# Stacks copied within SBUF in place of a trip through HBM, and 57 products without a reader on TensorE

## The chip, the cores and the metric

The kernel runs on all 8 cores of one Trainium2 chip. Each core does the same work on its own eighth of the batch, and no core talks to another. The time of an execution is that of the slowest core, in microseconds (us) on the device. The names of the engines in the profile are PE (TensorE), DVE (VectorE), ACT (ScalarE), POOL (GpSimd) and SP (SyncE, which here issues nearly all transfers).

## What is computed

Two layers over x of shape 64 x 128 x 256, with a second sequence ctx of the same shape. Each layer is a cross attention with 16 heads of 16 channels and then a feed-forward part; a layer norm stands ahead of each (four in all, called s = 0 to 3), and each part is added to x. Cut to what matters, in plain form:

```
q, k, v = norm(x) @ wq + bq, ctx @ wk + bk, ctx @ wv + bv        # layer 0; layer 1 without biases
scores  = q_h @ k_h.T / sqrt(16)                                   # 16 heads, 128 x 128 each
scores  = where(mask == 0, -1e9, scores)                           # layer 1: keys past a length are hidden
x       = x + softmax(scores) @ v_h @ wo
layer 0: x = x + relu(norm(x) @ quantised(W1) + b1) @ quantised(W2) + b2
layer 1: 8 experts try to reconstruct norm(x); the one with the least error picks the adapter that is added
```

A core has 8 sequences of 128 tokens.

## The kernel before

The 8 sequences go in NP = 4 pairs p of PB = 2, so that a tile has T = 256 columns. The program is one block for each engine. In each engine's block, small functions (steps) are defined, and a table written out by hand (SP_ORDER, PE_ORDER and so on) says in which order the engine runs them; `scores 0 1 5` is the step scores with layer 0, pair 1, quad 5. An engine takes its steps strictly in that order, and every step waits on semaphores for its inputs and for the buffers it overwrites. Nothing else orders the work. SP's table also holds all loads, so a transfer that waits keeps those behind it waiting.

For a layer l and a pair p the way to the scores is this. The step `keys` (line 1232) forms eight products of ctx with wk; `turn` (1214) transposes the normed x, `copy_xT` takes it out of PSUM, and `queries` (1244) does the same for wq. Keys and queries are then each split in a high and a low half in half precision: ScalarE's step `high` (778, 782) writes the high half, VectorE's step `low` (979, 984) the rest, into the buffer `packed`. In layer 0 `bias_q` (967) first adds a bias to the queries. The buffer has 128 partitions, 16 channels by 8 heads, while a product for one head needs its channels on the partitions. So the halves are sent out and come back in another order: SP's step `spill` (539) writes both halves to the HBM tensor scr, and `stack` reads it back into the rows of `ks` (556) or `qs` (552): 64 rows, in which high and low of the keys meet high and low of the queries in every combination. Row 64 (MASK_ROW) of `ks` is read from HBM too (567), in layer 0 zeros, in layer 1 the row for the lengths. There are NR = 3 places in a ring for stacks.

The step `scores` (1278) then forms four products for four heads, in layer 0 after a product with `veil` and the hidden keys (1261), which has 512 columns of bf16. Eight such quads j = 0 to 7 make a pair, in the two banks S0 and S1. VectorE's `maximum` (1004) takes the row maxima of a bank of scores; `max_high`, `max_low` and `turn_max` split and turn them, and SP's step `maxima` (576) copies them to rows 65 and 66 of `qs`. With them `scores_t` (1294) forms the scores again, transposed and with the maximum already taken off, ScalarE's `exps` (791) puts exp of them in pT, and `mix` (1308) forms the product with v. `values` (1255) makes v, `output` (1320) the product with wo.

VectorE and GpSimd also quantise the two weights of layer 0: ScalarE's `sum_weights` (726) sums their absolute values, GpSimd adds over partitions (704), and `quantise` (892 to 899) scales and rounds them on VectorE. `count` (1222) is a product of the mask with ones, whose operand `onesb` holds ones in bf16. TensorE's first step waits for the constants, `veil` (622) the last of them. `claim` makes TensorE wait until the last reader of a PSUM bank has finished; BANKS says which results share a bank.

Of the kernel before, what the change touches and what calls it, by code (L numbers as in the profile page):

```python
# [9 lines left out]
F16 = mybir.dt.float16  # L10
# [81 lines left out]
ones_columns 0; ones_columns 1; k_rows 1; k_rows 2; normalise 0 0 0; normalise 0 0 1; high 0 1 0; copy_xT 0 0  # L92
normalise 0 1 0; normalise 0 1 1; high 0 0 0; copy_xT 0 1; sum_weights; high 0 1 1; high 0 0 1; round_weights 0
high 0 1 2; exps 0 0 0; exps 0 0 1; exps 0 0 2; exps 0 0 3; exps 0 0 4; exps 0 0 5; normalise 0 2 0; normalise 0 2 1
exps 0 0 6; copy_xT 0 2; exps 0 0 7; round_weights 1; high 0 0 2; exps 0 1 0; values1 0; exps 0 1 1; high 0 1 3
high 1 1 0; normalise 0 3 0; exps 0 1 2; exps 0 1 3; normalise 0 3 1; exps 0 1 4; exps 0 1 5; copy_xT 0 3; exps 0 1 6
normalise 1 0 0; normalise 1 0 1; copy_xT 1 0; exps 0 1 7; high 0 0 3; relus 0 0; split_high; h_highs 0 0; relus 0 1
h_highs 0 1; relus 0 2; h_highs 0 2; relus 0 3; h_highs 0 3; high 1 1 1; normalise 1 1 0; normalise 1 1 1; exps 0 2 0
exps 0 2 1; copy_xT 1 1; exps 0 2 2; exps 0 2 3; exps 0 2 4; exps 0 2 5; relus 1 0; h_highs 1 0; normalise 2 0 0
normalise 2 0 1; exps 0 2 6; exps 0 2 7; relus 1 1; copy_xT 2 0; h_highs 1 1; relus 1 2; h_highs 1 2; high 1 0 0  # L100
exps 0 3 0; relus 1 3; exps 0 3 1; h_highs 1 3; exps 0 3 2; exps 0 3 3; normalise 1 2 0; normalise 1 2 1; high 1 1 2
copy_xT 1 2; exps 0 3 4; relus 2 0; exps 0 3 5; h_highs 2 0; exps 0 3 6; exps 0 3 7; normalise 2 1 0; normalise 2 1 1
relus 2 1; copy_xT 2 1; h_highs 2 1; relus 2 2; h_highs 2 2; relus 2 3; h_highs 2 3; high 1 0 1; exps 1 0 0
normalise 1 3 0; normalise 1 3 1; exps 1 0 1; copy_xT 1 3; exps 1 0 2; exps 1 0 3; normalise 2 2 0; relus 3 0
normalise 2 2 1; h_highs 3 0; relus 3 1; h_highs 3 1; relus 3 2; copy_xT 2 2; h_highs 3 2; exps 1 0 4; exps 1 0 5
relus 3 3; high 1 0 2; exps 1 0 6; h_highs 3 3; exps 1 0 7; high 1 1 3; exps 1 1 0; exps 1 1 1; values1 1; exps 1 1 2
exps 1 1 3; normalise 2 3 0; normalise 2 3 1; exps 1 1 4; copy_xT 2 3; exps 1 1 5; exps 1 1 6; normalise 3 0 0
normalise 3 0 1; exps 1 1 7; high 1 0 3; copy_xT 3 0; hd_relus 0 0; hd_relus 0 1; values1 2; squares 0 0; exps 1 2 0
exps 1 2 1; squares 0 1; exps 1 2 2; exps 1 2 3; squares 0 2; exps 1 2 4; normalise 3 1 0; normalise 3 1 1
squares 0 3; exps 1 2 5; copy_xT 3 1; exps 1 2 6; exps 1 2 7; squares 0 4; squares 0 5; hd_relus 1 0; squares 0 6  # L110
squares 0 7; hd_relus 1 1; exps 1 3 0; exps 1 3 1; exps 1 3 2; values1 3; exps 1 3 3; squares 1 0; squares 1 1
squares 1 2; exps 1 3 4; normalise 3 2 0; normalise 3 2 1; a_relus 0; exps 1 3 5; squares 1 3; squares 1 4
copy_xT 3 2; exps 1 3 6; exps 1 3 7; squares 1 5; squares 1 6; hd_relus 2 0; squares 1 7; hd_relus 2 1; squares 2 0
squares 2 1; squares 2 2; squares 2 3; normalise 3 3 0; normalise 3 3 1; a_relus 1; squares 2 4; copy_xT 3 3
squares 2 5; squares 2 6; squares 2 7; hd_relus 3 0; hd_relus 3 1; squares 3 0; squares 3 1; relu_each 0; squares 3 2
squares 3 3; squares 3 4; a_relus 2; squares 3 6; squares 3 5; squares 3 7; relu_each 1
# [3 lines left out]
epsilons 0 1; any_of 1; low 0 1 0; shifts 0 1; bias_q 0; any_rows 1; low 0 0 0; bias_q 1; quantise 0; quantise 1  # L120
low 0 1 1; values0 0; low 0 0 1; quantise 2; quantise 3; maximum 0 0 0; maximum 0 0 1; quantise 4; maximum 0 0 2
maximum 0 0 3; max_high 0 0 0; quantise 5; max_low 0 0 0; turn_max 0 0 0; maximum 0 0 4; maximum 0 0 5; maximum 0 0 6
maximum 0 0 7; max_high 0 0 1; max_low 0 0 1; turn_max 0 0 1; quantise 6; quantise 7; maximum 0 1 0; maximum 0 1 1
statistics 0 2; maximum 0 1 2; maximum 0 1 3; epsilons 0 2; max_high 0 1 0; maximum 0 1 4; max_low 0 1 0; any_of 2
turn_max 0 1 0; low 0 1 2; shifts 0 2; maximum 0 1 5; statistics 0 3; turn_out 0 0 0; epsilons 0 3; invert 0 0 0
maximum 0 1 6; maximum 0 1 7; max_high 0 1 1; scale_out 0 0 0; max_low 0 1 1; turn_back 0 0 0; turn_max 0 1 1
any_rows 2; bias_q 2; turn_out 0 0 1; low 0 0 2; any_of 3; invert 0 0 1; length_rows; scale_out 0 0 1; shifts 0 3
turn_back 0 0 1; values0 1; low 0 1 3; low 1 1 0; add_att 0 0; statistics 1 0; epsilons 1 0; shifts 1 0
turn_out 0 1 0; invert 0 1 0; scale_out 0 1 0; turn_back 0 1 0; any_rows 3; x_lows 0; bias_q 3; maximum 0 2 0
low 0 0 3; maximum 0 2 1; turn_out 0 1 1; invert 0 1 1; maximum 0 2 2; maximum 0 2 3; scale_out 0 1 1; max_high 0 2 0  # L130
max_low 0 2 0; turn_back 0 1 1; turn_max 0 2 0; maximum 0 2 4; maximum 0 2 5; values0 2; add_att 0 1; statistics 1 1
epsilons 1 1; maximum 0 2 6; maximum 0 2 7; max_high 0 2 1; shifts 1 1; max_low 0 2 1; turn_max 0 2 1; split_low
low 1 1 1; maximum 0 3 0; maximum 0 3 1; x_lows 1; maximum 0 3 2; maximum 0 3 3; max_high 0 3 0; max_low 0 3 0
add_ffn 0; turn_max 0 3 0; statistics 2 0; epsilons 2 0; maximum 0 3 4; shifts 2 0; turn_out 0 2 0; invert 0 2 0
scale_out 0 2 0; turn_back 0 2 0; maximum 0 3 5; maximum 0 3 6; values0 3; maximum 0 3 7; turn_out 0 2 1
max_high 0 3 1; invert 0 2 1; max_low 0 3 1; scale_out 0 2 1; turn_back 0 2 1; turn_max 0 3 1; low 1 0 0; add_att 0 2
statistics 1 2; epsilons 1 2; shifts 1 2; turn_out 0 3 0; invert 0 3 0; scale_out 0 3 0; low 1 1 2; x_lows 2
add_ffn 1; statistics 2 1; maximum 1 0 0; epsilons 2 1; turn_back 0 3 0; maximum 1 0 1; shifts 2 1; maximum 1 0 2
maximum 1 0 3; max_high 1 0 0; turn_out 0 3 1; max_low 1 0 0; invert 0 3 1; turn_max 1 0 0; maximum 1 0 4
scale_out 0 3 1; turn_back 0 3 1; maximum 1 0 5; low 1 0 1; add_att 0 3; statistics 1 3; epsilons 1 3; maximum 1 0 6  # L140
shifts 1 3; maximum 1 0 7; max_high 1 0 1; add_ffn 2; statistics 2 2; epsilons 2 2; x_lows 3; max_low 1 0 1
turn_max 1 0 1; shifts 2 2; turn_out 1 0 0; maximum 1 1 0; maximum 1 1 1; invert 1 0 0; maximum 1 1 2; maximum 1 1 3
# [97 lines left out]
def build(nc, x, lens, mask, mask_t, wq0, wk0, wv0, wo0, w1t, w2t,  # L240
          wq1, wk1, wv1, wo1, w_base, wd1, wd2, small_in, bv_in, ob_in, adapters, ctx_in, out):
    with ExitStack() as ctx:
# [12 lines left out]
        def dram(name, shape, dt):  # L255
# [1275 lines left out]
```

## Time and profile before

| | |
|---|---|
| median of three runs | 242.36 us (241.62 to 243.12) |
| profiled execution | 241.99 us, the span of its slowest core 240.2 us |
| spans of the 8 cores | 235.8 to 240.2 us |
| busy: TensorE, VectorE, ScalarE, GpSimd | 214.5, 178.8, 152.9, 71.9 us |
| read from HBM, written to HBM | 19.75 MB, 5.25 MB |

The span runs from the first to the last instruction of a core; what lies around it, 1.8 us here, belongs to the time too. A busy time is the time in which an engine had an instruction in work. Lines of the profile name the line of the kernel, the engine, the tile written and the tile read. A releaser, after an arrow, is what ended an engine's idle time. "Landing" is the time from the issue of a transfer until its last byte is in place. Where a row is marked xN, N instructions follow each other at the same line.

### The profile page before, as it was taken

The numbers are of one execution on the slowest core, as the hardware profiler recorded it, in microseconds if no ns is written. First come the engines' busy times: TensorE is split into PE (matmuls) and PEld (weight loads), VectorE is DVE, ScalarE is ACT, GpSimd is POOL, SyncE is SP. The second block draws the span as 40 slices with busy tenths as digits, with TensorE's granted clock in tenths as the row PEclk, the third lists the DMA queues.
The fourth block names the chain that finished last, engine by engine and source line by source line (L and its number), as shares of the span: only waits on it lengthen the run. The fifth ranks groups of instructions, "written<-read, shape, count | busy, mean of one in ns | idle before, by whom it ended". The sixth has DMA issues, their size and how long they took to land.

```text
span 240.2 us, 5715 instructions; the slowest of 8 cores (235.8 to 240.2 us)
## 1 busy us (share of the span) xinstructions
PE 214.5 (89%) x2100; PEld 170.1 (71%) x2100; DVE 178.8 (74%) x492; ACT 152.9 (64%) x363; POOL 71.9 (30%) x91
## 2 busy tenths in 40 slices
PE   0486757999899999999999999899999999979994
PEld 0365525677688788888889898688788777757772
DVE  6434569979979987666968487887999966966851
ACT  8846331556748366474694891765898698596930
POOL 7880100535453522053353352201101411403000
PEclk9999999999999999999999999999999999999999
DMA  4994967485844545413106205414710210212011
GB/s 114 249 281 152 232 190 167 116 280 157 220 118 112 147 108 125 91 44 91 44 4 168 57 1 136 117 47 99 165 23 3 70 43 5 66 44 54 16 46 44
DMA packets 23135, 25.50 MB, mean 106 GB/s; under 512 B 8106, under 2 KB 20900, under 8 KB 22084
## 3 DMA queue, kind: packets, MB, share of 16 engines
q1 hardware_dynamic: 22724, 23.95, 37.9%
q0 software_dynamic: 384, 1.18, 1.8%
q8 instruction: 17, 0.28, 0.5%
q14 instruction: 10, 0.08, 0.1%
HBM read 19.75 MB, written 5.25 MB: 104 GB/s over the span
## 4 chain that ended last, share of the span: by engine, by line
PE 76%; DMA 8%; SPq 5%; DVE 4%; ACT 4%; issue 2%; DVEq 0%; ACTq 0%
PE psum L1308 6%; PE psum L1320 6%; PE psum L1244 6%; PE psum L1343 6%; PE psum L1294 6%; PE psum L1370 5%; PE psum L1356 5%; PE psum L1232 5%; PE psum L1334 5%; PE psum L1278 5%; DMA ctxT<-in_ctx 5%; PE psum L1255 5%; PE psum L1261 4%; DMA qs<-scr 3%; PE psum L1214 3%; PE psum L1397 3%
## 5 line engine op out<-in xcount | busy, mean ns | idle before, releaser
L791 ACT ACTIVATE pT<-psum 128x512 f32<-128x512 f32 x64 | 36.2, 595 | 27.5 <-PE psum L1294 27.4
L1004 DVE TENSOR_REDUCE mx<-psum 128x4 f32<-128x512 f32 x64 | 42.2, 680 | 7.5 <-PE psum L1278 7.2
L854 ACT ACTIVATE dif<-dif 128x256 f32<-128x256 f32 x64 | 25.8, 408 | 5.1 <-DVE dif L1108 5.0
L1108 DVE SCALAR_TENSOR_TENSOR dif<-psum,small,xT 128x256 f32<-128x256 f32 x64 | 26.5, 476 | 3.4 <-PE psum L1370 3.4
L697 POOL TENSOR_TENSOR hhl<-work,hhl 128x512 f16<-128x512 f32 x16 | 18.6, 1162 | 25.2 <-ACT hhl L823 25.1
L1278 PE MATMUL psum<-ks,qs 65*128 65x128 f16 x256 | 24.2, 219 | 0.0
L1294 PE MATMUL psum<-qs,ks 67*128 67x128 f16 x256 | 23.5, 219 | 0.0
L665 POOL TENSOR_TENSOR rstd<-veps,mhalf 128x2 f32<-128x2 f32 x16 | 11.3, 708 | 40.5 <-DVE veps L921 40.4
L1294 PEld LDWEIGHTS psum<-qs,ks 67*128 67x128 f16 x256 | 18.4, 98 | 6.6 <-ACT pT L791 0.8
L1278 PEld LDWEIGHTS psum<-ks,qs 65*128 65x128 f16 x256 | 18.4, 97 | 6.6 <-issue 1.0
L719 ACT ACTIVATE xn<-xr,shift,rstd 128x256 f32<-128x256 f32 x32 | 17.6, 595 | 5.5 <-DVE shift L936 5.4
L1244 PE MATMUL psum<-xT,wq 128*128 128x256 f32 x64 | 17.3, 418 | 2.5 <-DVE packed L984 1.8
L1232 PE MATMUL psum<-ctxT,wk 128*128 128x256 f32 x64 | 17.3, 418 | 1.7 <-DMA ctxT<-in_ctx 1.7
L1308 PE MATMUL psum<-pT,v 128*32 128x128 f32 x512 | 17.3, 276 | 1.1 <-ACT pT L791 1.1
L1255 PE MATMUL psum<-wv,ctxT 128*128 128x256 f32 x64 | 15.6, 387 | 1.7 <-DMA bvb<-in_bv 0.8
L1035 DVE STREAM_TRANSPOSE otok<-psum 128x256 f32<-128x256 f32 x32 | 12.3, 424 | 5.8 <-PE psum L1308 5.8
L1320 PE MATMUL psum<-wo,attT 128*128 128x256 f32 x64 | 15.7, 388 | 1.0 <-issue 0.7
L1356 PE MATMUL psum<-xT,wd1s 128*128 128x256 f32 x64 | 15.8, 389 | 0.7 <-ACT xT L766 0.7
L1334 PE MATMUL psum<-xs,w1q 128*128 128x256 f16 x128 | 16.3, 273 | 0.0
L1244 PEld LDWEIGHTS psum<-xT,wq 128*128 128x128 f32 x64 | 12.6, 208 | 4.9 <-DVE packed L984 2.1
L1261 PE MATMUL psum<-hide,veil 128*128 128x512 bf16 x32 | 12.2, 383 | 4.2 <-DMA qs<-scr 2.2
L1308 PEld LDWEIGHTS psum<-pT,v 128*32 128x32 f32 x512 | 13.0, 109 | 4.1 <-ACT pT L791 1.6
(125 smaller groups left out, 450.9 us busy)
## 6 DMA issues: line engine op xcount, KB each, us to landing
scr<-packed SPq DMA_DIRECT2D x16, 256.0 KB, 2.3
ks<-scr SPq DMA_DIRECT2D x16, 256.0 KB, 4.2
qs<-scr SPq DMA_DIRECT2D x8, 512.0 KB, 5.0
xr<-in_x SPq DMA_DIRECT2D x4, 256.0 KB, 3.1
ctxT<-in_ctx SPq DMA_DIRECT2D x4, 256.0 KB, 5.8
dif<-in_w1t SPq DMA_DIRECT2D x1, 1024.0 KB, 8.5
hhl<-in_w2t SPq DMA_DIRECT2D x1, 1024.0 KB, 11.1
qs<-mrows SPq DMA_DIRECT2D x64, 2.0 KB
```

The lines of the kernel that those rows point to most:

```text
L791: nc.scalar.activation(pT[:, j], XB[j % 2][:], ACT.Exp, scale=SCALE).then_inc(exp_done[l].sem, 1)
L1004: nc.vector.reduce_max(mx[:, l, b, 2 * s + half::4], SB[j % 2][:].rearrange("p (a t) -> p a t", a=4), AX.X).then_inc(max_done[l].sem, 1)
L1108: ins = nc.vector.scalar_tensor_tensor(out=dif[:, e % 4, k], in0=bank[f"rec{e}"][:, k * T:k * T + T], scalar=bd2s[:, e, k:k + 1], in1=xT3[ ...
L1232: ins = nc.tensor.matmul(dst[:, m * T:m * T + T], wk[l][:, k, m * P:m * P + P], ctxT[:, p, k * T:k * T + T], start=(k == 0), stop=(k == KD ...
L1244: ins = nc.tensor.matmul(dst[:, m * T:m * T + T], wq[l][:, k, m * P:m * P + P], src[:, k], start=(k == 0), stop=(k == KD - 1))
L1255: ins = nc.tensor.matmul(dst[:, b * D:b * D + D], ctxT[:, p, k * T + b * P:k * T + b * P + P], wv[l][:, k], start=(k == 0), stop=(k == KD ...
L1278: ins = nc.tensor.matmul(S[:, a * P:a * P + P], qs[0:MASK_ROW + 1, r, h, t0:t0 + P], ks[0:MASK_ROW + 1, r, h, t0:t0 + P], start=(l == 1), ...
L1294: ins = nc.tensor.matmul(X[:, a * P:a * P + P], ks[0:ROWS, r, h, t0:t0 + P], qs[0:ROWS, r, h, t0:t0 + P], start=(l == 1), stop=(l == 1 or ...
L1308: ins = nc.tensor.matmul(V[32 * a:32 * a + 32, n * P:n * P + P], v2[l][:, b, n // 2 * UH + 2 * a + n % 2], pT[:, 4 * b + n, a * P:a * P + ...
L1320: ins = nc.tensor.matmul(dst[:, b * D:b * D + D], attT[:, l, b, k], wo[l][:, k], start=(k == 0), stop=(k == KD - 1))
L1334: ins = nc.tensor.matmul(dst[:, m * T:m * T + T], w1q[:, k, f0:f0 + P], xs16[:, part, k], start=(n == 0), stop=(n == 2 * KD - 1))
L1356: ins = nc.tensor.matmul(dst[:, m * T:m * T + T], wd1s[:, k, e0:e0 + 2].rearrange("p e r -> p (e r)"), xT3[:, p % 2, k], start=(k == 0), s ...
```

## The change

The HBM tensors scr and the step `spill` are gone. `stack` has one more argument, part (0 for the high half, 1 for the low one). It waits for that half alone, and for the ring's place, and issues two copies of 128 KB straight from `packed` to two blocks of 16 rows of `ks` or `qs`. The row of the mask or the lengths is a step of its own, `key_row`, with its own semaphore. ScalarE's `high` waits until the four stacks of the pair before have landed, where it waited for the spill. TensorE has a new step `warm`: one product of 128 x 128 ones with 512 columns of ones into a bank whose holder is done; nobody reads it, and the next user of the bank overwrites it.

```diff
-            def spill(l, j, p):
-                ((k_high if j else q_high)[l]).done(sp, p)
-                ((k_low if j else q_low)[l]).done(sp, p)
-                sp.dma_start(scr[l][j][p].rearrange("part d (h n) -> (d h) part n", h=UH),
-                             packed[l][j][:].rearrange("p part m t -> p part (m t)")).then_inc(scr_written[l][j], 16)
-            def stack(l, j, p):
+            def stack(l, j, p, part):
                 dst = (ks if j else qs)[:, ring(l, p)]
-                rows_of = dst.rearrange("r h t -> r (h t)")
                 if before(l, p, NR):
                     last, pair = before(l, p, NR)
                     st_ready[last].done(sp, pair)
-                sp.wait_ge(scr_written[l][j], 16 * (p + 1))
...
+                (((k_low if j else q_low) if part else (k_high if j else q_high))[l]).done(sp, p)
+                for n in range(2):
+                    r0 = (2 * n + part if j else 2 * part + n) * HD
+                    sp.dma_start(dst[r0:r0 + HD].rearrange("d (h m) t -> d h (m t)", m=KD),
+                                 packed[l][j][:, part].rearrange("p m t -> p (m t)")).then_inc(stacked[l][j], 16)
...
             def high(l, j, p):
                 (k_ready[l] if j else q_ready[1] if l else q_biased).done(act, p)
                 if p:
-                    act.wait_ge(scr_written[l][j], 16 * p)
+                    act.wait_ge(stacked[l][j], 64 * p)
...
+            def warm(k):
+                nc.tensor.matmul(vacate(k)[:].rearrange("p (a t) -> p a t", a=4), onesb[:],
+                                 onesb[:].unsqueeze(1).to_broadcast([P, 4, P]), start=True, stop=True)
...
                 if j == 0:
-                    pe.wait_ge(stacked[l][p], 64 if l or p < NR else 48)
+                    for side in range(2):
+                        pe.wait_ge(stacked[l][side], 64 * (p + 1))
+                    if l or p < NR:
+                        pe.wait_ge(row_landed[l][p], 16)
```

All five order tables are rewritten. The starts of TensorE's and SP's, before and after, with a run of equal steps written as a count:

```
PE before: count 0; keys 0 0; turn 0 0; queries 0 0; count 1; turn 0 1; queries 0 1; keys 0 1; values 0 0; values 0 1;
           scores 0 0 0 ... scores 0 0 7; keys 0 2; scores 0 1 0; scores 0 1 1; scores_t 0 0 0 ...
PE after:  warm 0 (38 times); keys 0 0; turn 0 0; count 0; warm 0 (3 times); queries 0 0; count 1; keys 0 1; turn 0 1;
           warm 0 (16 times); values 0 0; queries 0 1; scores 0 0 0; ... scores 0 0 3; values 0 1; scores 0 0 4; ...
           scores 0 0 7; keys 0 2; scores 0 1 0; scores 0 1 1; scores_t 0 0 0 ...
SP before: load_x 0; load_mask 0; weights 0; load_ctx 0; weights 1; weights 8; load_x 1; load_mask 1; weights 3; load_ctx 1;
           spill 0 1 0; spill 0 0 0; store_zeros; weights 2; stack 0 1 0; stack 0 0 0; spill 0 1 1; spill 0 0 1; load_ctx 2;
           stack 0 1 1; stack 0 0 1; maxima 0 0 0; load_x 2; load_mask 2; maxima 0 0 1; load_x 3; load_ctx 3 ...
SP after:  load_x 0; load_mask 0; weights 0; weights 8; load_ctx 1; load_ctx 0; weights 1; load_x 1; load_mask 1; weights 3;
           weights 2; store_zeros; stack 0 1 0 0; stack 0 1 0 1; stack 0 0 0 0; stack 0 0 0 1; key_row 0 0; key_row 0 1;
           load_ctx 2; load_mask 2; load_x 2; stack 0 1 1 0; stack 0 1 1 1; stack 0 0 1 0; stack 0 0 1 1; maxima 0 0 0 ...
```

weights 3 are the two weights to be quantised, 1 MB each, weights 2 the ones of the values. On ScalarE `ones_columns 1` goes behind the first normalising, and `sum_weights` goes ahead of `copy_xT 0 1`. On VectorE `bias_q 1` and `low 0 0 1`, which stood ahead of the first `maximum`, go behind the second and the fourth; `quantise 0` to `3`, `values0 0` and `low 0 1 1` stay ahead of it. Further back the tables hold the same steps in a slightly different order.

## Rows read from the trace of the kernel before

**Rows 1.** busy tenths in 40 slices of the span (6.0 us each), from the page

```profile
PE   0486757999899999999999999899999999979994
```

**Rows 2.** core 7, busy us of PE, PEld, DVE, ACT, POOL; clock, DMA share, GB/s

```profile
33.00:66.00 33.00, 29.82 (x284) 21.72 (x288) 30.37 (x82) 16.73 (x31) 11.09 (x14) 1.00 0.68 182
66.00:210.00 144.00, 142.30 (x1594) 117.20 (x1588) 114.85 (x316) 97.78 (x246) 43.04 (x45) 1.00 0.31 79
```

**Rows 3.** TensorE in order of time, core 7: start, us, line, count, [idle, releaser]

```profile
9.86 3.75 PE L1232 MATMUL psum<-ctxT,wk 128*128 128x256 f32 x8 [1.33 <-DMA ctxT<-in_ctx]
...
15.15 3.78 PE L1244 MATMUL psum<-xT,wq 128*128 128x256 f32 x8 [0.69 <-ACT xT L766]
...
21.36 1.99 PE L1244 MATMUL psum<-xT,wq 128*128 128x256 f32 x8 [1.81 <-DVE packed L984]
...
32.95 0.39 PE L1261 MATMUL psum<-hide,veil 128*128 128x512 bf16 x1 [2.18 <-DMA qs<-scr]
...
33.40 0.38 PE L1261 MATMUL psum<-hide,veil 128*128 128x512 bf16 x1
```

**Rows 4.** the same view, first keys of core 3, first veil of core 0

```profile
8.37 3.33 PE L1232 MATMUL psum<-ctxT,wk 128*128 128x256 f32 x8
...
29.47 0.39 PE L1261 MATMUL psum<-hide,veil 128*128 128x512 bf16 x1 [0.95 <-DMA qs<-scr]
```

**Rows 5.** spans and mean granted clock by core

```profile
core 0: 235.8 us, clock 0.993
...
core 7: 240.2 us, clock 1.000
```

**Rows 6.** TensorE in order of time, core 4, two veils four products apart

```profile
35.63 0.61 PE L1261 MATMUL psum<-hide,veil 128*128 128x512 bf16 x1
...
36.46 0.63 PE L1261 MATMUL psum<-hide,veil 128*128 128x512 bf16 x1
```

**Rows 7.** busy time of core 4 in 34 to 40 us, clock 0.50

```profile
34.00:40.00 6.00, 5.98 (x27) 4.22 (x26) 5.23 (x13) 0.00 (x0) 0.00 (x0) 0.50 0.82 178
```

**Rows 8.** SP's issues in order of time, core 7

```profile
15.62 6.12 SPq L539 DMA_DIRECT2D scr<-packed  x2
...
25.20 0.58 SPq L552 DMA_DIRECT2D qs<-scr  x1
```

**Rows 9.** GpSimd, ScalarE and VectorE in order of time, core 7

```profile
2.26 0.57 POOL L622 TENSOR_SCALAR veil<-ident 128x128 bf16<-128x128 f32 x1
...
13.65 0.84 ACT L778 ACTIVATE packed<-psum,small 128x256 f16<-128x256 f32 x2 [2.22 <-PE psum L1232]
...
20.86 1.91 ACT L726 ACTIVATE w1q<-dif 128x2048 f16<-128x2048 f32 x1
...
23.39 0.88 DVE L967 SCALAR_TENSOR_TENSOR psum<-anyb,small,psum 128x256 f32<-128x256 bf16 x2 [2.09 <-PE psum L1244]
24.83 0.15 DVE L892 TENSOR_SCALAR gam<-gam 128x1 f32<-128x1 f32 x1 [0.56 <-POOL gam L704]
...
25.99 0.88 DVE L979 SCALAR_TENSOR_TENSOR packed<-psum,small,packed 128x256 f16<-128x256 f32 x2 [0.81 <-ACT packed L778]
27.96 0.76 DVE L994 TENSOR_TENSOR v<-psum,bvb 128x256 f32<-128x256 f32 x2 [1.10 <-PE psum L1255]
28.64 0.68 DVE L984 TENSOR_TENSOR packed<-psum,packed 128x512 f16<-128x512 f32 x1
29.23 1.28 DVE L897 TENSOR_SCALAR dif<-dif,gam 128x2048 f32<-128x2048 f32 x1
...
33.60 1.29 DVE L1004 TENSOR_REDUCE mx<-psum 128x4 f32<-128x512 f32 x2 [1.83 <-PE psum L1278]
```

**Rows 10.** DMA issues from the page: count, KB, median us to landing

```profile
scr<-packed SPq DMA_DIRECT2D x16, 256.0 KB, 2.3
ks<-scr SPq DMA_DIRECT2D x16, 256.0 KB, 4.2
qs<-scr SPq DMA_DIRECT2D x8, 512.0 KB, 5.0
```

More of the change, by code:

```diff
@@ L91 @@
 ACT_ORDER = """
[L92 to L106, printed above, removed]
@@ L112 @@
[L112 to L116, printed above, removed]
+ones_columns 0; k_rows 1; k_rows 2; normalise 0 0 0; normalise 0 0 1; ones_columns 1; high 0 1 0; copy_xT 0 0
@@ L120 @@
[L120 to L129, printed above, removed]
@@ L161 @@
+differences 2 3; shifts 3 3; differences 2 4; differences 2 5; differences 2 6; add_up 1; differences 2 7; choose 2
+hd_lows 3 0; differences 3 0; differences 3 1; hd_lows 3 1; differences 3 2; differences 3 3; differences 3 4
+differences 3 5; differences 3 6; differences 3 7; add_up 2; choose 3; keep_chosen 0; keep_chosen 1; add_up 3
 """
 PE_ORDER = """
-count 0; keys 0 0; turn 0 0; queries 0 0; count 1; turn 0 1; queries 0 1; keys 0 1; values 0 0; values 0 1
-scores 0 0 0; scores 0 0 1; scores 0 0 2; scores 0 0 3; scores 0 0 4; scores 0 0 5; scores 0 0 6; scores 0 0 7
@@ L165 @@
-keys 0 2; scores 0 1 0; scores 0 1 1; scores_t 0 0 0; scores_t 0 0 1; scores 0 1 2; scores_t 0 0 2; scores 0 1 3
-scores_t 0 0 3; scores 0 1 4; scores_t 0 0 4; scores_t 0 0 5; scores 0 1 5; scores 0 1 6; scores_t 0 0 6; mix 0 0 0
-keys 0 3; turn 0 2; count 2; scores 0 1 7; scores_t 0 0 7; queries 0 2; mix 0 0 1; values 1 0; scores_t 0 1 0
-scores_t 0 1 1; keys 1 0; scores_t 0 1 2; scores_t 0 1 3; output 0 0; scores_t 0 1 4; scores_t 0 1 5; turn 0 3
-scores_t 0 1 6; mix 0 1 0; values 0 2; count 3; scores_t 0 1 7; turn 1 0; queries 0 3; scores 0 2 0; ffn_up 0 0
@@ new lines @@
+warm 0; warm 0; warm 0; warm 0; warm 0; warm 0; warm 0; warm 0; warm 0; warm 0; warm 0; warm 0; warm 0; warm 0; warm 0
+warm 0; warm 0; warm 0; warm 0; warm 0; warm 0; warm 0; warm 0; keys 0 0; turn 0 0; count 0; warm 0; warm 0; warm 0
+queries 0 0; count 1; keys 0 1; turn 0 1; warm 0; warm 0; warm 0; warm 0; warm 0; warm 0; warm 0; warm 0; warm 0
+warm 0; warm 0; warm 0; warm 0; warm 0; warm 0; warm 0; values 0 0; queries 0 1; scores 0 0 0; scores 0 0 1
+scores 0 0 2; scores 0 0 3; values 0 1; scores 0 0 4; scores 0 0 5; scores 0 0 6; scores 0 0 7; keys 0 2; scores 0 1 0
@@ new lines @@
+scores 0 1 1; scores_t 0 0 0; scores_t 0 0 1; scores 0 1 2; scores 0 1 3; scores_t 0 0 2; scores_t 0 0 3; scores 0 1 4
+turn 0 2; scores 0 1 5; scores_t 0 0 4; scores_t 0 0 5; scores 0 1 6; scores 0 1 7; scores_t 0 0 6; mix 0 0 0
+keys 0 3; count 2; scores_t 0 0 7; queries 0 2; mix 0 0 1; scores_t 0 1 0; values 1 0; scores_t 0 1 1; keys 1 0
+output 0 0; scores_t 0 1 2; scores_t 0 1 3; scores 0 2 0; scores 0 2 1; scores_t 0 1 4; turn 0 3; scores_t 0 1 5
+scores 0 2 2; scores_t 0 1 6; scores 0 2 3; mix 0 1 0; scores 0 2 4; turn 1 0; count 3; queries 0 3; scores_t 0 1 7
@@ L596, in _ @@
             steps = {f.__name__: f for f in (
-                load_x, load_ctx, load_mask, weights, spill, stack, maxima, store, store_zeros, store_lengths)}
+                load_x, load_ctx, load_mask, weights, stack, key_row, maxima, store, store_zeros, store_lengths)}
             for step, *which in order(SP_ORDER):
```

205 lines of the change are left out of this document (116 added, 89 removed).

## The prediction

> **What bounds the kernel now.** I read the table of busy slices first, then busy time by stretch, the order of time on each engine up to 66 us, the spans by core, and the DMA issues. TensorE's slices are nearly full from the ninth on, so the free time lies in front [rows 1]. From 66 to 210 us it is full but for 1.7 us; from 33 to 66 it is idle for 3.2 of 33, with VectorE busy for 30.4 [rows 2]. So this is a TensorE program with a slow start: what the change can win is how early the first scores run, and how little stands idle up to 66 us.
>
> Core 7, the slowest, starts its first key products at 9.86, when ctx lands, and its first scores at 32.95, after a wait for the query stack [rows 3]. Core 0 starts its first scores at 29.47 [rows 4] and ends 4.4 us earlier [rows 5]. Span less first score is 206.3 on core 0 and 207.2 on core 7: a microsecond won at the first score is nearly one won at the end.
>
> Two things are late there. First, eight key products take 3.75 us at 9.86 and eight query products 3.78 at 15.15, but 1.99 at 21.36 [rows 3]. The core works at the lower of two speeds until about 18.9. The clock column shows 1.00 there, but the same doubling stands where it reads 0.50 [rows 7]: on core 4 the step from veil to veil, 1024 columns, is 0.83 us, on core 7 it is 0.45 [rows 3, 6]. Second, the way of the stacks: the query spill ends its issue at 21.74, the query stack is issued at 25.20 behind other transfers [rows 8] and releases TensorE only at 32.95 [rows 3].
>
> **Part 1, the 38 products ahead of keys 0 0.** TensorE's entry wait ends when veil is written, at 2.26 + 0.57 = 2.83 [rows 9]; their operand is set before. A product of 512 columns costs 0.42 at the low speed (0.83/2) and 0.22 at the high one (0.45/2) [rows 3, 6]. How long the low speed lasts under steady products no row shows. Bounds: on core 3 eight key products took 3.33 in place of 3.75, so the last two were fast, 2.6 us after the first began at 8.37 [rows 4]; on core 7 it was 9.1 us after 9.86, with gaps between [rows 3]. I take 4.5, nearer to core 3, as the new products leave no gap: 10.7 slow ones, then 27.3 x 0.22 = 6.0. keys 0 0 starts at S = 2.83 + 4.5 + 6.0 = 13.3 (12.4 by 2.6 us, 15.5 by 9.1). ctx 0, now behind ctx 1, may land 3.4 us later than 9.86 before it shows. So the new products hold back the first keys by 3.4 us, and return 1.8 at keys 0 0 and 1.8 at queries 0 0.
>
> **Part 2, from S to the first score.** Keys 1.9; ScalarE's high part 0.84 [rows 9] and copy of as many columns, 0.6, with handovers, so queries 0 0 start at S + 3.5 (turn 0 0, count 0 and three new products fit into this gap) and end at S + 5.4; count 1, keys 0 1 and turn 0 1 to S + 7.8; 16 new products of 0.22 to S + 11.3; values 0 0 and queries 0 1 at 1.9 each to S + 15.1. With S = 13.3 the first score stands at F = 28.5 (27.6 to 30.7), 4.45 earlier than 32.95. But values 0 1 has moved behind it, 1.9 us of work: net 2.5.
>
> **Part 3, the stacks.** Sixteen spills and 24 stack transfers become 64 direct ones, issued by SP in order, high halves as soon as they are there. The query stack's issue took 0.58 [rows 8]; at that SP spends 37 us on the 64, and at most 23 on the 40 before. They stand in groups of two or four between other steps, so a maxima step right behind a group starts up to 2.3 later if the group's last input comes as late as its own; I cost this at nothing where the order puts maxima after inputs that were there before, and leave the rest to rival D. Query low 0 0 0 is done at S + 7.8 = 21.1 (bias 0.88, high 0.6, low 0.68 after the queries [rows 9]), the last stack issued by 22.2. How long a direct copy takes no row shows: 2.3 us median for a spill out of SBUF, 4.2 for a key stack into it, 5.0 for the query stack [rows 10], and 7.7 for the one at 25.20 [rows 3, 8]. I take 4.2, the nearest in size and destination: landed at 26.4, before F. The wait goes, and TensorE's own queue is late next.
>
> A rule speaks against it. The Trainium skill (SBUF — State Buffer, Door 1: The DMA port swizzle) has 104 GB/s measured for transfers that touch only partitions 0 to 15, and 189 for 0 to 31; each new copy touches 16. By that a copy of 128 KB would take 1.3 us and the pair of a part up to 2.5, an estimate, against 1.4 for an old 32-row copy: the landing would be about a microsecond later, and the sum the same. No row of this trace has a 16-row copy.
>
> ScalarE's high part now waits for the four stacks of the pair before, not for the spill. For keys of pair 1 these are issued by about 18 and needed near 25.7: covered, at 7.7 just not. load_x 2, load_ctx 2 and load_mask 2 now go ahead of the second stacks on SP, 0.5 to 0.6 each, while VectorE's low parts are still to come: nothing. Read and write of HBM fall by 8.4 and 4.2 MB (24 and 16 transfers [rows 10]), and 8.4 within SBUF take their place: nothing on the path.
>
> **Part 4, VectorE.** It paces the first scores, so its first maximum matters as much. sum_weights now stands ahead of copy_xT 0 1 on ScalarE, and its loads behind one more ctx; it began at 20.86 [rows 9], I take 21.1. Two of 1.91 and two readings are 3.9 us, which leaves copy_xT 0 1 at 25.7, before its reader at 26.6. VectorE's first quantise step goes from 24.83 to 25.1; two short steps (0.4), 1.28, values 0.76, 1.23 and the key low 0.88 put the first maximum at 29.8 against 33.60 [rows 9]: 3.8 earlier. But bias_q 1 (0.88) and low 0 0 1 (0.68) now come after it: net 2.2.
>
> **Sum.** The lesser of 2.5 and 2.2 counts. Of the 3.2 us idle from 33 to 66 I take 0.5 back, for ctx 3 and mask 2 loaded earlier. Nothing from 66 us on: the same products. 241.99 (the profiled execution: span 240.2 and 1.8 around it) less 2.7 is 239.3. That execution lies 0.37 under the median of the runs, 242.36, so as a median I say **239.7**.
>
> **Rivals.** (A, the sum above, 0.44.) Its own bounds, S from 12.4 to 15.5, and the spread of cores give 238.3 to 241.4; two thirds of it lie under 239.9.
>
> (B, more comes, 0.18.) TensorE goes fast within 2.6 us, F is 27.6, net 3.4, and values 0 1 and earlier loads fill 2 of the 3.2 us that were idle [rows 2]: 242.36 - 5.4 = 237.0. Against it: VectorE has 30.4 of 33 there.
>
> (C, slower, 0.16.) The new products overrun. If all 38 run at the low speed, S = 2.83 + 38 x 0.42 = 18.8, F = 34, and with values 0 1 behind it the loss is 1.1 + 1.9 = 3.0: 245.3. It decides from S = 15.9 on, where F less the old 32.95 is minus 1.9. For it: core 7 needed 9.1 us to speed up [rows 3], which makes S 15.5, next to the turn. Against: core 3, with fewer gaps, was quicker [rows 4].
>
> (D, given back, 0.15.) The start is earlier, but the stretch that VectorE paces swallows it, as part of its list has been put after the first maximum: 242.0.
>
> (E, the direct stacks are no quicker, 0.07.) They decide once the last takes over 6.3 us to land (28.5 - 22.2). At the 7.7 of the crowded stretch the first score comes at 29.9 and leaves 1.1 of A's gain or so: 241.1. The port rule above, by which copies of 16 rows are the slow kind, stands on this side.
>
> **Numbers.** 1% (2.4 us) is about what a measurement of this kernel tells from no change. Faster by more: two thirds of A, and B, 0.47. Within: the rest of A, D and E, 0.37. Slower: C, 0.16. The range goes just past B and halfway into C, 236.6 to 243.6, and leaves out the rest of C and a little under B.
>
> **What would show it.** keys 0 0 at 13.3 with eight products in 1.99; the first scores at 28.5 with no DMA as releaser; the first maximum at 29.8; a spread of cores narrower than 235.8 to 240.2, since all start by the count of products and no longer by the landing of ctx; idle from 33 to 66 us below 3.2. Wrong if the first products stay at 0.42 to the end, if the scores still wait for a stack, or if the lead of 33 us is gone at 66.

## The result, and the profile after

The changed kernel takes 255.43 us as the median of four runs (255.28 to 255.89), the kernel before 242.19 beside it: 1.055 times as long, 95% interval 1.051 to 1.058, so 13 us more. The forecast was 239.7 with a range of 236.6 to 243.6. The direction was wrong, and the time lies outside the range. Here and below a ratio leaves out the executions in which the cores of one die show a lower clock and take longer.

The page of the changed kernel shows where to look: 40 slices of 6.3 us. The rows are, from the top, TensorE's busy tenths, its clock, and the share and the rate of the DMA engines; then come the issues of the stacks (count, KB each, median us to landing).

```profile
PE   5999599999499999999998999599999999978995
...
PEclk9999959999779999999999999858999999999999
DMA  5999945289795900424165009932100111102111
GB/s 129 259 255 199 189 99 100 75 265 131 106 179 103 110 11 3 72 19 70 23 78 88 0 6 126 148 63 60 28 3 3 35 35 41 53 19 62 39 41 41
...
ks<-packed SPq DMA_DIRECT2D x32, 128.0 KB, 4.6
qs<-packed SPq DMA_DIRECT2D x32, 128.0 KB, 4.5
```

The head of TensorE's row is full, as the new products stand there. Then there are holes in its 5th, 11th and 26th slice, and in the clock row the fall comes with or right behind each: 5 in the 6th, 7 and 7 in the 11th and 12th, 8, 5 and 8 from the 26th, where every figure of before was 9. The DMA row shows a third thing. In slices 3 and 4 the engines are full and move 255 and 199 GB/s, but in slice 14 they are full at 110 and in slices 25 and 26 at 126 and 148. A stack copy of 128 KB lands after 4.6 us, where a key stack of 256 KB took 4.2 [rows 10].

All cores are slower, not one. The quickest and the slowest of the eight, span and mean granted clock:

```profile
core 3: 248.8 us, clock 0.973
...
core 5: 253.3 us, clock 0.953
```

TensorE in order of time on core 5, the slowest. The columns are those of [rows 3]:

```profile
2.89 11.14 PE L1213 MATMUL psum<-onesb 128*128 128x512 bf16 x38 [2.89 <-POOL veil L618]
13.87 1.89 PE L1240 MATMUL psum<-ctxT,wk 128*128 128x256 f32 x8
...
32.19 0.40 PE L1269 MATMUL psum<-hide,veil 128*128 128x512 bf16 x1 [2.10 <-DMA qs<-packed]
...
32.81 0.63 PE L1269 MATMUL psum<-hide,veil 128*128 128x512 bf16 x1
33.23 0.63 PE L1289 MATMUL psum<-ks,qs 65*128 65x128 f16 x4
...
68.03 0.59 PE L1269 MATMUL psum<-hide,veil 128*128 128x512 bf16 x1 [3.51 <-DMA qs<-packed]
```

The first products end about when I said, and keys 0 0 start at 13.87 (forecast 13.3) at full speed. But the first scores start at 32.19, not 28.5. They still wait for a query stack. The fourth copy of the queries was issued from 22.72 to 23.30, and the chain of work that ended last shows how long it took to land:

```profile
22.72 8.85 DMA qs<-packed
```

That is 8.85 us, twice the median of its kind. One quad later, at 32.81, the core is at the low speed: 0.42 from the veil to its four products, against 0.22 for the quad before. At 68.03 the same happens for the scores of pair 2, with a wait of 3.5 us, and the low speed again behind it.

The rate at which the copies go is seen where little but stacks and 2 KB maxima is in flight (in the second stretch, expert weights too from 158.85 on). SP in order of time, and the busy times of two stretches (PE, PEld, DVE, ACT, POOL, then clock, DMA share, GB/s):

```profile
83.31 1.21 SPq L547 DMA_DIRECT2D qs<-packed  x2
...
151.04 2.47 SPq L547 DMA_DIRECT2D ks<-packed  x4
153.55 2.49 SPq L547 DMA_DIRECT2D qs<-packed  x4
156.08 2.67 SPq L572 DMA_DIRECT2D qs<-mrows  x4
158.85 2.09 SPq L535 DMA_DIRECT2D w1q<-in_adapters  x2
```

```profile
84.00:89.00 5.00, 5.00 (x34) 4.11 (x33) 2.16 (x6) 2.88 (x7) 2.96 (x3) 1.00 1.13 112
156.00:161.00 5.00, 3.49 (x32) 2.95 (x29) 2.75 (x9) 2.78 (x6) 0.69 (x1) 1.00 1.15 116
```

From 84 to 89 us the sixteen DMA engines are full (the column adds up the times of packets and can pass 1), and they move 112 GB/s. From 156 to 161 it is 116, with TensorE at work for only 3.5 of 5 us. The spills and stacks of before moved 12.6 MB and those of after 8.4, but the share of the engines' time that SP's queue took rose from 37.9% to 42.8% of the span (packets, MB, share, of the kernel before and then of the changed one):

```profile
q1 hardware_dynamic: 22724, 23.95, 37.9%
...
q1 hardware_dynamic: 26180, 19.76, 42.8%
```

The rule of the Trainium skill that the prediction set aside (SBUF — State Buffer, Door 1: The DMA port swizzle: 104 GB/s for a transfer that touches partitions 0 to 15, 189 for 0 to 31) agrees with these rows, 112 and 116.

What that does at 156: the eight copies of layer 1's keys 3 and queries 2, issued from 151.04 to 156.04, are a megabyte, nine microseconds at 112 GB/s. A maxima step issued at 156.08 stands behind them, and the expert weights from 158.85 behind that. In the chain that ended last the maxima, of 2 KB each, take 4.95 us to land; the second row is the same step of run f2 below, where the stacks around it are quick:

```profile
158.14 4.95 DMA qs<-mrows
...
151.37 1.69 DMA qs<-mrows
```

TensorE, in order of time:

```profile
162.35 0.59 PE L1289 MATMUL psum<-ks,qs 65*128 65x128 f16 x4 [2.86 <-issue]
...
168.22 3.73 PE L1252 MATMUL psum<-xT,wq 128*128 128x256 f32 x8
```

It runs dry before 162.35, 2.9 us. The profile names no releaser there; by the order of TensorE's table this is `scores 1 2 0`, which needs the queries 2 just issued. Then it does eight query products in 3.73 at 168.22, where they cost 1.9 at full speed; the page has the clock at 0.8 and 0.5 there.

### The profile page after: what moved, and what is told of

Read it like the earlier page. It is cut to its first block, busy times and chain, and to the rows that moved or that the text cites. A ratio compares the mean times of both kernels' runs of the same rounds, so it can differ in the third digit from the quotient of the medians.

```text
span 253.3 us, 5843 instructions; the slowest of 8 cores (248.8 to 253.3 us)
## 1 busy us (share of the span) xinstructions
PE 233.3 (92%) x2157; PEld 180.4 (71%) x2157; DVE 175.1 (69%) x492; ACT 153.6 (61%) x363; POOL 71.7 (28%) x91
## 3 DMA queue, kind: packets, MB, share of 16 engines
q1 hardware_dynamic: 26180, 19.76, 42.8%
## 4 chain that ended last, share of the span: by engine, by line
PE 72%; SPq 10%; DMA 8%; ACT 3%; DVE 3%; issue 3%; POOL 1%; POOLq 0%; DVEq 0%; ACTq 0%
DMA qs<-packed 6%; PE psum L1289 6%; PE psum L1381 6%; PE psum L1345 6%; PE psum L1319 6%; PE psum L1367 5%; PE psum L1305 5%; PE psum L1269 5%; SPq L547 4%; PE psum L1213 4%; PE psum L1331 4%; PE psum L1252 4%; PE psum L1354 4%; PE psum L1263 4%; PE psum L1222 3%; PE psum L1240 3%
## 5 line engine op out<-in xcount | busy, mean ns | idle before, releaser
L1289 PE MATMUL psum<-ks,qs 65*128 65x128 f16 x256 | 26.8, 235 | 3.9 <-issue 3.9
L1289 PEld LDWEIGHTS psum<-ks,qs 65*128 65x128 f16 x256 | 20.4, 105 | 11.5 <-issue 7.4
L1305 PE MATMUL psum<-qs,ks 67*128 67x128 f16 x256 | 24.9, 226 | 0.3 <-DMA qs<-mrows 0.3
L1305 PEld LDWEIGHTS psum<-qs,ks 67*128 67x128 f16 x256 | 19.5, 102 | 7.6 <-issue 1.7
L1269 PE MATMUL psum<-hide,veil 128*128 128x512 bf16 x32 | 13.8, 430 | 5.9 <-DMA qs<-packed 5.6
L1213 PE MATMUL psum<-onesb 128*128 128x512 bf16 x57 | 15.6, 438 | 2.9 <-POOL veil L618 2.9
L1263 PE MATMUL psum<-wv,ctxT 128*128 128x256 f32 x64 | 17.2, 417 | 1.0 <-DMA bvb<-in_bv 1.0
L1319 PE MATMUL psum<-pT,v 128*32 128x128 f32 x512 | 18.1, 285 | 0.0
L812 ACT ACTIVATE work<-psum,small 128x256 f32<-128x256 f32 x32 | 13.4, 471 | 3.7 <-PE psum L1345 3.7
L1240 PE MATMUL psum<-ctxT,wk 128*128 128x256 f32 x64 | 15.6, 386 | 0.0
```

The costliest lines, as they stand in the source:

```text
L1263: ins = nc.tensor.matmul(dst[:, b * D:b * D + D], ctxT[:, p, k * T + b * P:k * T + b * P + P], wv[l][:, k], start=(k == 0), stop=(k == KD ...
L1269: nc.tensor.matmul(dst[:].rearrange("p (a t) -> p a t", a=4), veil[:], hidden_keys.unsqueeze(1).to_broadcast([P, 4, P]), start=True, stop= ...
L1289: ins = nc.tensor.matmul(S[:, a * P:a * P + P], qs[0:MASK_ROW + 1, r, h, t0:t0 + P], ks[0:MASK_ROW + 1, r, h, t0:t0 + P], start=(l == 1), ...
L1305: ins = nc.tensor.matmul(X[:, a * P:a * P + P], ks[0:ROWS, r, h, t0:t0 + P], qs[0:ROWS, r, h, t0:t0 + P], start=(l == 1), stop=(l == 1 or ...
L1319: ins = nc.tensor.matmul(V[32 * a:32 * a + 32, n * P:n * P + P], v2[l][:, b, n // 2 * UH + 2 * a + n % 2], pT[:, 4 * b + n, a * P:a * P + ...
```

## The experiments

Each ran against the kernel before on the same chip; a ratio is to that, with its 95% interval, and runs on different chips are compared by their ratios. Theory P is that a copy into 16 neighbouring rows is held to about 105 GB/s, and the whole queue with it. Theory G is that the 38 first products hold back the masks, and by them VectorE's first maximum.

**Every fourth row (e1_spread).** The products of queries and keys sum over the rows of a stack, so the order of the rows is free as long as both sides have the same.

```diff
-                    r0 = (2 * n + part if j else 2 * part + n) * HD
-                    sp.dma_start(dst[r0:r0 + HD]...
+                    c = 2 * n + part if j else 2 * part + n
+                    sp.dma_start(dst[c:MASK_ROW:4]...
```

> The changed kernel with one edit: each direct stack copy writes rows c, c+4, ..., c+60 in place of 16 neighbouring rows; the same copies, bytes and order, the same products, and the same result, since queries and keys are permuted alike. Theory P (a copy into 16 neighbouring rows is held to the about 105 GB/s that the trace of the changed kernel shows at 83 to 90 us, and the queue behind it with it): the rate in such stretches rises to near 200 GB/s, the median landing falls from 4.5 us to about 3, the first scores no longer wait for a stack and start at 28.5 to 29.5, the time falls from 255.4 to 240 to 245. Rival S (copies of 1 KB pieces from SBUF to SBUF are slow whatever their rows) and rival W (the 57 products are what costs): 254 to 256, as before.

242.31 us, ratio 0.9993 (0.9964 to 1.0022). This one edit takes back all of the 13 us, with the same tables and the same 57 products. Its page (the last row is SP's queue, with the packets and bytes of the changed kernel):

```profile
PEclk9999958999979999999999999999999999999999
DMA  5999823277377300211133004462000210211011
...
ks<-packed SPq DMA_DIRECT2D x32, 128.0 KB, 2.5
qs<-packed SPq DMA_DIRECT2D x32, 128.0 KB, 2.6
...
q1 hardware_dynamic: 26180, 19.76, 31.5%
```

and two of its stretches:

```profile
147.00:151.00 4.00, 4.00 (x51) 3.43 (x44) 1.49 (x5) 0.66 (x2) 0.62 (x1) 1.00 0.73 204
155.00:165.00 10.00, 9.91 (x130) 8.37 (x123) 8.80 (x25) 6.51 (x14) 1.28 (x2) 1.00 0.66 148
```

The queue's share falls from 42.8% of 253.3 us to 31.5% of 240.8, which is 33 us less of full engines. The same eight copies of layer 1, issued from 145.2 to 150.3 here, run at 204 GB/s with the engines not even full, the landings are 2.5 and 2.6 us, and TensorE is busy for 9.9 of 10 us at full clock where it had 6.9 in the same stretch of the changed kernel. The rivals named there fall: the copies still read pieces of 1 KB from SBUF (S), and the products are still there (W).

**Without the products (e2_no_products).** All 57 entries `warm 0` gone from TensorE's table, neighbouring rows as in the change.

> The changed kernel without its 57 products that nobody reads, all else as it is. Rival W: most of the 13 us come back, 243 to 246. Theory P: keys 0 0 start near 11 in place of 13.9, but slow again, and the stack copies still run at 105 GB/s, so 251 to 255, at most 3 us less.

252.41 us, ratio 1.041 (1.033 to 1.049). Within P's band: the products aren't what costs 13 us, but here they cost some 3. How they do so beside slow stacks I did not follow.

**The tables of before (e3 and e4).** There are no products, and the five tables are those of before, but for SP's; there each spill becomes

```diff
-spill 0 1 0; spill 0 0 0; store_zeros; weights 2; stack 0 1 0; stack 0 0 0
+stack 0 1 0 0; stack 0 1 0 1; stack 0 0 0 0; stack 0 0 0 1; store_zeros; weights 2; key_row 0 0
```

and e4 writes every fourth row.

> The direct stacks alone: the five order tables of the kernel before, each spill replaced by the direct copies of both halves into neighbouring rows, no extra products. Theory P: slower than before, 246 to 252, because landings are late and the maxima copies queue behind. Rival T (the new tables are what costs, as they were made for stacks that land sooner): 240 to 243, as before or a little less. Rival W: 241 to 243.

> As the run before, the tables of before and no products, but each copy writes every fourth row. Theory P: near 200 GB/s, the first scores 2 to 4 us before those of the kernel before, 238 to 241. Rival S: no better than with neighbouring rows.

255.62 (1.053, 1.045 to 1.062) and 250.33 (1.036, 1.028 to 1.045). The first is slower than expected, the second missed by 10 us. But both have a fault of their own. Put where the spill stood, a stack makes SP wait for a free place of the ring, with loads and maxima behind it, and `weights 2` comes after eight stack copies. What SP of e4 waited for (us in total, times, longest; L1301 is TensorE's line of scores_t; in e3 it is 16.5):

```profile
SPq L543 <- PE psum L1301: 16.3, 3, 9.6
```

So e3 doesn't say what 16 neighbouring rows cost in the tables of before. That the new tables are what costs is ruled out by e1, which keeps them.

**The same at the old place of the stacks (e6_tables_of_before_spread_late).**

> The tables of before with direct copies into every fourth row, but at the place of the old stack steps in SP's order, not of the spills. The 250.3 of the run with them at the place of the spills is put down to SP: it waited 16.3 us in stacks for the ring while the weights of the values and the maxima stood behind. If so: 239 to 243. If the tables of before don't suit direct stacks wherever they stand: 247 or more.

243.85, ratio 1.007 (1.004 to 1.011), just over its band. So the place was most of what e4 lost. But direct stacks in the old tables bring nothing, rather the loss of a microsecond or two.

**Where the bytes come from (e9 and e10).** The kernel before with its spills, and stacks read from HBM as four copies of 16 rows, of 8 KB a row.

```diff
+                for part in range(2):
+                    for n in range(2):
+                        r0 = (2 * n + part if j else 2 * part + n) * HD
+                        sp.dma_start(rows_of[r0:r0 + HD], scr[l][j][p][part]).then_inc(stacked[l][p], 16)   # e9
+                        sp.dma_start(rows_of[r0 // HD:MASK_ROW:4], ...                                      # e10
```

> The kernel before, its stacks still read from HBM, but each as four copies of 128 KB into 16 neighbouring rows of 8 KB, like the blocks of the change (32 key and 32 query copies in place of 16 and 8). Theory P (the few rows written are what limits, wherever the bytes come from): landings of 5 us and more, the DMA engines full at about 105 GB/s while they run, 248 to 256. Rival S (the limit is in reading 1 KB pieces from SBUF): 241 to 244.

> As the run before, but each copy from HBM writes every fourth row. Theory P: near 200 GB/s, 241 to 244, like the kernel before. If four copies per tensor are themselves the cost: as slow as with neighbouring rows.

250.56 (1.035, 1.028 to 1.042) and 243.18 (1.009, 1.007 to 1.012). The issues, first of e9, then of e10:

```profile
ks<-scr SPq DMA_DIRECT2D x32, 128.0 KB, 4.7
qs<-scr SPq DMA_DIRECT2D x32, 128.0 KB, 5.3
```

```profile
ks<-scr SPq DMA_DIRECT2D x32, 128.0 KB, 2.9
qs<-scr SPq DMA_DIRECT2D x32, 128.0 KB, 2.8
```

The same number of copies, the same source, pieces of 8 KB and not of 1 KB: neighbouring rows 4.7 and 5.3 us, every fourth 2.9 and 2.8. It is the rows written, not the source and not the size of a piece. Four copies in place of one or two cost about 1% (e10).

**Which stacks reach the end (f1, f2, f3).** Every fourth row under a condition, neighbouring rows else: `(l, p) == (0, 0)`, `(l, p) != (0, 0)`, `l == 0`.

> The changed kernel, every fourth row for the stacks of layer 0, pair 0 alone, neighbouring rows for the seven other pairs. If the first scores carry the loss: 243 to 247. If it is the later stacks, which come late one after another and leave the clock low: 250 to 254, with the first scores at 28 all the same.

> The mirror: neighbouring rows for the first pair, every fourth for the rest. If the first scores carry the loss: 250 to 254. If the later stacks do: 243 to 246.

> Every fourth row in layer 0, neighbouring rows in layer 1, where TensorE had idle time only near 155 to 165 us and low clock to 175. If the two layers share the 13 us by what stood idle or slow in them: 246 to 249. If layer 0 has it all: 242 to 244.

254.78 (1.052, 1.046 to 1.059), 241.89 (1.003, 1.000 to 1.006) and 250.56 (1.035, 1.028 to 1.042). Two of the bands are missed: f2 lies under 243 to 246, and f3 over 246 to 249. The first scores of f1 and then of f2:

```profile
28.63 0.38 PE L1270 MATMUL psum<-hide,veil 128*128 128x512 bf16 x1 [0.27 <-issue]
...
30.55 0.38 PE L1270 MATMUL psum<-hide,veil 128*128 128x512 bf16 x1 [2.20 <-DMA qs<-packed]
```

The stacks that the prediction had looked at, those of the first pair, carry next to nothing of the loss: f1 has its first scores at 28.63 (27.2 to 29.4 over the cores) and ends like the change; f2 waits 2.2 us for its first stack and ends like e1, within about 1 us. These three ran on one chip beside each other, so their times can be subtracted: layer 1 carries 250.56 - 241.89 = 8.7 us, pairs 1 to 3 of layer 0 the other 254.78 - 250.56 = 4.2. Two stretches of f3:

```profile
154.00:164.00 10.00, 6.72 (x72) 5.46 (x71) 4.91 (x16) 3.69 (x7) 1.96 (x3) 0.67 0.94 129
164.00:174.00 10.00, 10.00 (x85) 8.16 (x85) 6.20 (x16) 4.66 (x10) 0.00 (x0) 0.82 0.23 53
```

TensorE stands for 3.3 us and runs at low clock for two thirds of the first stretch (a mean of 0.67 between 0.5 and 1) and about a third of the second (0.82). In f3 this starts at the same place as in the change, before the same `scores 1 2 0`, though the stacks of layer 0 were quick.

**Without products, quick stacks (e5_spread_no_products).** e1 without its 57 products.

> The changed kernel with every fourth row written and without the 57 products. With quick stacks, theory G (the 38 products hold back count 0, with it the masks on GpSimd, the gamma sum, and so VectorE's first maximum, which e1 had at 31.95 and not at 29.8) says that the products cost about as much as they return: 240 to 243, within 1% of 242.3. Rival C1 (the products earn their keep by the clock): 244 to 247. Rival W (they only cost): 238 to 240.

240.55, ratio 0.992 (0.989 to 0.996): as G had it, in its lower half. With quick stacks too the 57 products cost a little more than they return. The first maximum starts at 30.0 to 31.9 over the cores, in e1 at 31.4 to 33.0.

**Quantise later (e7_spread_quantise_late).** e1 with steps moved in two tables:

```diff
-ACT: sum_weights; copy_xT 0 1; high 0 1 1; round_weights 0; high 0 0 1
+ACT: copy_xT 0 1; high 0 1 1; sum_weights; high 0 0 1; round_weights 0
-DVE: low 0 0 0; quantise 0 to 2; values0 0; quantise 3; low 0 1 1; maximum 0 0 0 ...
+DVE: low 0 0 0; values0 0; low 0 1 1; maximum 0 0 0 ... turn_max 0 0 0; quantise 0 to 2; maximum 0 0 4; maximum 0 0 5; quantise 3 to 5
```

> The run with every fourth row (242.3), and sum_weights moved behind high 0 1 1 on ScalarE, round_weights 0 behind high 0 0 1, and quantise 0 to 5 behind the first maxima on VectorE. Theory G: the first maximum comes at 29 to 30 in place of 31.95, TensorE's 3.6 us wait for it goes, 238.5 to 240.5. Rival D (whatever is won at the start is given back in the stretch that VectorE paces): 241.5 to 243.

239.19, ratio 0.986 (0.981 to 0.991). The first maximum starts at 28.90:

```profile
28.90 1.29 DVE L1000 TENSOR_REDUCE mx<-psum 128x4 f32<-128x512 f32 x2 [0.63 <-PE psum L1289]
```

**22 first products (e8_spread_22_first, f4_spread_22_first_only).** e1 with 22 in place of 38; f4 drops the 3 and the 16 further on as well.

> The run with every fourth row (242.3), with 22 first products in place of 38, so that they end near 10.5, as ctx lands. Theory G: keys 0 0 near 11, the masks and the gamma sum 2.5 us sooner, the first maximum near 29.5: 239 to 241. Rival C1: fewer products leave the clock low longer, 242 to 244.

> Every fourth row, the 22 first products, and none of the 3 and 16 further on, beside the 237.9 of the run with all 41 and the 240.6 of the run with none. If the first group alone pays: 237 to 239. If the clock falls again in the second pause, or the wait for values fills it anyway: 239 to 241.

237.87 (0.983, 0.977 to 0.988) and 238.11 (0.988, 0.982 to 0.994). e8 came out under its band of 239 to 241. It has the lowest time found, 3.8 us or 1.8% under the 241.66 of the kernel before beside it. TensorE and then VectorE of e8:

```profile
10.99 1.97 PE L1239 MATMUL psum<-ctxT,wk 128*128 128x256 f32 x8 [0.99 <-DMA ctxT<-in_ctx]
...
26.65 0.38 PE L1268 MATMUL psum<-hide,veil 128*128 128x512 bf16 x1
```

```profile
29.70 1.28 DVE L999 TENSOR_REDUCE mx<-psum 128x4 f32<-128x512 f32 x2
```

The keys start as ctx lands, at full speed, and the first maximum 2.3 us before that of e1. In f4 the second pause is 4.3 us long and the value products after it are slow, 3.78 for eight:

```profile
22.96 3.78 PE L1260 MATMUL psum<-wv,ctxT 128*128 128x256 f32 x8 [4.33 <-DMA bvb<-in_bv]
```

Yet its time can't be told from e8's: the intervals overlap. Against e5, which has no products, e8 is about 1% faster and the intervals just don't touch; f4's overlaps both. So the products of e8 pay about 1%, and which of them do it stays open.

**22 products alone (e11_before_with_22_products).** The kernel before, the 22 ahead of its first step.

> The kernel before with 22 products ahead of its first step and nothing else. If the products help by the clock alone: keys and queries of pair 0 save 1.8 us each on the cores that had them slow, but the first scores wait for the stacks through HBM and the first keys start no sooner: 239 to 241.5. Rival W: 241.5 to 243.

240.94, ratio 0.998 (0.995 to 1.002): no change.

```profile
9.88 1.97 PE L1238 MATMUL psum<-ctxT,wk 128*128 128x256 f32 x8 [0.41 <-DMA ctxT<-in_ctx]
...
31.28 0.39 PE L1267 MATMUL psum<-hide,veil 128*128 128x512 bf16 x1 [2.50 <-DMA qs<-scr]
```

The keys are at full speed, but that brings nothing that could be measured while the first scores wait 2.5 us for a stack through HBM. With the quick stacks and the new tables it does.

**Both (e12_spread_22_quantise_late).**

> Every fourth row, 22 first products (237.9) and the late quantise steps (239.2 with 38). If their gains are of two waits: the first maximum near 27.5, TensorE's 2.7 us wait for maxima at 29 shrinks, 235 to 237. If both took the same wait away: 237.5 to 238.5.

239.91, ratio 0.996 (0.992 to 1.001). A miss: worse than either alone. Its slowest core waits 1.8 us for the bias of the values, 1.7 for the first query stack and 2.3 for maxima, so the start was bound by other things; why it is slower at the end, I did not find out.

## Why the prediction was wrong

**The cost of a direct copy (Part 3): failed, and it is the whole result.** "I take 4.2, the nearest in size and destination", with the port rule set beside it as "the sum the same". As a median the size was near: 4.6 and 4.5. For the one copy that it was used on it was half of what was measured: issued at 22.72, it landed after 8.85 us, and "the wait goes" did not hold. The larger failure was to ask only when the first stack lands. I weighed the rule at one place, where I had it change about a microsecond. But a rate is a property of all 64 copies: 8.4 MB at 112 GB/s are 75 us of full DMA engines, at 204 GB/s 41, and the shares of SP's queue in the two forms differ by about as much, 33 us. With groups of four and eight copies, each group holds the queue for 5 to 9 us, and what SP issues behind it (the next stack, maxima, expert weights) comes later by up to as much. The bytes fell by a third, and I read that as "nothing on the path".

**"Nothing from 66 us on: the same products": failed, the term that was missing.** The products are the same, but TensorE waits for their stacks at 68 and near 160 and then works at low clock. Layer 1 costs 8.7 us by f3 against f2, and pairs 1 to 3 of layer 0 another 4.2; I had both at zero.

**Rival E, "the direct stacks are no quicker": the nearest to what happened, with a price of 241.1 and a chance of 0.07.** Its price was worked out from the first scores, and f1 and f2 show that these carry next to nothing.

**The first products (Part 1): right in when they end, not in what they return.** S = 13.3 against 13.87 and 13.27 in e1; the low speed of 4.5 us against 5.2 (38 x 0.22 = 8.4, the rest of 10.98 is half the low stretch). The 1.8 us at keys 0 0 came back. The 1.8 at queries 0 0 was read from core 7 alone: the other seven cores of the kernel before have 1.99 there, and without any product the eight of e5 have 1.99 to 2.25. Rival C, the overrun, did not happen.

**From S to the first scores (Part 2): right, once the copies are quick.** F = 28.5; e1:

```profile
13.27 1.89 PE L1240 MATMUL psum<-ctxT,wk 128*128 128x256 f32 x8
...
28.03 0.38 PE L1269 MATMUL psum<-hide,veil 128*128 128x512 bf16 x1
...
32.68 0.61 PE L1269 MATMUL psum<-hide,veil 128*128 128x512 bf16 x1 [3.60 <-DVE mx L1000]
```

It is 28.03. In the changed kernel itself it was 32.19, 3.7 later than forecast: 2.1 are the wait for the query stack, the failure of Part 3, 1.0 is a wait for the bias of the values, which the sum did not have, and 0.6 the later S.

**VectorE's first maximum (Part 4): 29.8 was mis-sized by 2.** In e1 it starts at 31.95, and TensorE, having filled both banks, waits 3.6 us for it and falls to low clock at 32.68, the last row above. VectorE of e1:

```profile
27.77 0.15 DVE L888 TENSOR_SCALAR gam<-gam 128x1 f32<-128x1 f32 x1 [6.78 <-POOL gam L700]
...
31.95 1.28 DVE L1000 TENSOR_REDUCE mx<-psum 128x4 f32<-128x512 f32 x2
```

I took the first quantise step from ScalarE's sums, 25.1; it came at 27.77. GpSimd is what was late, as the releaser in its row says. GpSimd in the changed kernel, then GpSimd and ScalarE's sum of the first weight in e1:

```profile
21.17 1.19 POOL L653 TENSOR_SCALAR hide<-mqf,allc 128x128 bf16<-128x128 f32 x2
27.85 0.78 POOL L700 PARTITION_ALL_REDUCE gam<-gam  x2 [5.49 <-ACT w2q L722]
```

```profile
27.34 0.78 POOL L700 PARTITION_ALL_REDUCE gam<-gam  x2 [5.57 <-issue]
```

```profile
23.31 0.19 ACT L722 ACTIVATION_READ_ACCUMULATOR w1q<-dif 128x1 f32 x1
```

The gamma sum of the first weight needs only ScalarE's sum of that weight, which is there at 23.50 in e1, 3.8 us before. So ScalarE isn't what held it, though the first row names it. The gamma sum starts 5.5 us after the hide step ends at 22.36, and in e1, e5 and e8 also 5.5 to 5.6 us after that step (6.4 in the kernel before). The hide step waits, through the mask of pair 1, for count 0. In the kernel before count 0 was TensorE's first step, and the hide step was done at 18.04; in e5, where count 0 stands behind keys 0 0 and turn 0 0 but no product stands ahead, at 20.38; in e1, with the products too, at 21.76. So the new order, with count 0 further back, had a price of 2.3 us there and the products one of 1.4, and the sum had neither. e8, with 16 fewer, has the gamma sum at 25.10 and the first maximum at 29.70, and e7, which moves the quantise steps out of the way, has it at 28.90; both are some 1.3 to 1.7% under e1 by their ratios. That is what was left between e1's 242.3 and the 239.7 of the sum, as far as it is known.

**Rival D, given back: what happened in e1.** Its first maximum is 1.65 us earlier than that of before (31.95 against 33.60 [rows 9]), and bias_q 1 and low 0 0 1, 1.56 us of work, have moved behind it. So VectorE won nothing, and e1 is at 0.999.

**The spread of cores** did not narrow: the two rows of cores above, 248.8 and 253.3, lie 4.5 us apart, those of [rows 5] 4.4.

## What to carry to other kernels

Before a transfer is made direct, work out the rate of its kind and multiply it by all of its bytes, and then ask what else stands in the same queue; the landing of the first one says little. Where the Trainium skill states a limit for a shape, cost it at every place where the shape is used. A copy into few rows can often be spread for nothing: where a product sums over the rows, write every fourth one. And filler work ahead of an engine's first step also holds back each small step behind it, and so does a large step put ahead of a small one: end the filler when the data lands, and look at who waits for the small step.

## What the runs showed of the hardware

Copies into 16 neighbouring partitions ran at 112 GB/s with all 16 DMA engines full (116 in a stretch with some expert weights); into every fourth partition of 64 at 204, from SBUF; from HBM the landings went from 4.7 and 5.3 us to 2.9 and 2.8 by the same edit. The same packets and bytes took 42.8% of 253.3 us of the engines in the one form and 31.5% of 240.8 in the other. A transfer of 2 KB issued behind eight slow copies landed after 4.95 us, behind quick ones after 1.69. GpSimd's partition reduce started 5.5 to 5.6 us after the last ordinary GpSimd instruction in the changed kernel and in e1, e5 and e8, though that instruction ended at four different times between 19.57 and 22.36; what fills those 5.5 us the traces don't show. Waits of 2.1, 3.5 and 2.9 us on TensorE were followed by several microseconds at half clock, at 33, 68 and 162 us of the changed kernel, so there a late transfer cost more than its wait.
